# Reading twelve chunks of each gathering pass row by row from SyncE's queue, with a ring of six groups in the maximum

## What was changed

In each of the four passes three groups (12 chunks, 1,536 edges) are no longer gathered by GpSimd. TensorE transposes the row numbers of these groups at the start of the pass, and ScalarE writes them to SBUF as integers. SyncE then loads 16 of them at a time into registers and issues one DMA for each row, into a buffer of its own beside the ring. In `aggregate` it does so in one go, as far as its two buffers allow, for the groups 60, 120 and 180. In `both_sums` and in the maximum it issues eight rows after the block transfer of each group, for the groups 68, 132 and 196, and 70, 134 and 198. GpSimd goes on to the next group at these places, and TensorE waits for the rows of each such chunk. The maximum's ring grows from four groups to six, and one intermediate of `both_sums` becomes bf16.

```diff
@@ -762,18 +762,30 @@
             in_full(turn_of)
 
 
+def fetch_row(nc, engine, queue, known, nums, p, out, table):
+
+    if p % 16 == 0:
+        known[:] = nc.values_load_multi_w_load_instructions(
+            nums[:, p:p + 16], engines=[engine], min_val=0, max_val=table.shape[0] - 1,
+            skip_runtime_bounds_check_because="sort_edges cuts the rows of all edges and holes off at the last one")[1]
+    return queue.dma_start(out[p:p + 1, :], table[bass.ds(known[p % 16], 1), :])
+
+
 def both_sums(nc, g, h_dram, rows_dram):
 
     width = D + 1
+    by_hand = (68, 132, 196)
     OUT_GROUPS = CHUNKS[1] // GRP
     PER = [GRP // grain for grain in GRAIN]
     with ExitStack() as ctx:
         m = Mem(nc, ctx, "both")
         rows = m.sb("rows", [P, BODY, width])
         out_rows = m.sb("out_rows", [P, BODY, W_ROW])
+        hand_rows = m.sb("hand_rows", [P, 5, width])
+        nums = m.sb("nums", [GRP, len(by_hand), P], I32)
         hot = m.sb("hot", [P, BODY, P])
         out_hot = m.sb("out_hot", [P, BODY, P])
-        far = m.sb("far", [P, 2, GRP, P])
+        far = m.sb("far", [P, 2, GRP, P], BF16)
         ring_row = m.sb("ring_row", [P, BODY], I32)
         ring_end = m.sb("ring_end", [P, BODY, 2])
         sums = m.ps("sums", [P, 4, 512])
...
@@ -789,14 +803,35 @@
         def slot(n):
             return slice(n % RING * GRP, (n % RING + 1) * GRP)
 
+        def hand_at(n, q):
+            return hand_rows[:, (by_hand.index(n) * GRP + q) % 5, :]
+
+        def landings(n):
+            return 16 * GRP * sum(k % RING == n % RING and k not in by_hand for k in range(n + 1))
+
         @block.sync
         def _(sp):
+            known = []
+
+            def fetch(first, last):
+                for k in range(first, min(last, len(by_hand) * GRP * P)):
+                    c, r = divmod(k, P)
+                    n, q = by_hand[c // GRP], c % GRP
+                    if c >= 5 and r == 0:
+                        sp.wait_ge(summed, by_hand[(c - 5) // GRP] + 1)
+                    fetch_row(nc, mybir.EngineType.SP, sp, known, nums[q:q + 1, c // GRP, :], r, hand_at(n, q)[:, 0:D],
+                              h_dram.ap()).then_inc(hand_in[n][q], 16)
+
             for n in range(OUT_GROUPS):
                 if n >= RING:
                     sp.wait_ge(out_summed, n - RING + 1)
                     sp.wait_ge(kept, n - RING + 1)
                 sp.dma_start(out_rows[:, slot(n), :],
                              rows_at[:, n * GRP:(n + 1) * GRP, :]).then_inc(streamed[n % RING], 16)
+                if n == RING - 1:
+                    sp.wait_ge(numbered, 1)
+                if n >= RING - 1:
+                    fetch((n - RING + 1) * 8, (n - RING + 2) * 8)
 
         @block.scalar
         def _(act):
@@ -819,6 +854,8 @@
 
             for n in range(RING):
                 stage(n)
+            act.wait_ge(turned, 1)
+            nc.scalar.copy(nums[:], sums[0:GRP, 0:len(by_hand), 0:P]).then_inc(numbered, 1)
             for n in range(RING):
                 keep(n)
             for n in range(RING, GROUPS):
@@ -829,8 +866,11 @@
 
         @block.gpsimd
         def _(pool):
+            nc.gpsimd.memset(hand_rows[:, :, D:width], 1.0)
             nc.gpsimd.memset(rows[:, :, D:width], 1.0).then_inc(ready, 1)
             for n in range(GROUPS):
+                if n in by_hand:
+                    continue
                 pool.wait_ge(staged, n + 1)
                 for j in range(slot(n).start, slot(n).stop):
                     pool.indirect_dma_start(rows[:, j, 0:D], None, h_dram.ap(), bass.IndirectOffsetOnAxis(
@@ -838,6 +878,10 @@
 
         @block.tensor
         def _(pe):
+            for i, n in enumerate(by_hand):
+                last = nc.tensor.transpose(sums[0:GRP, i, 0:P], g.rec[0][:, n * GRP:(n + 1) * GRP, 0], g.ident[:])
+            last.then_inc(turned, 1)
+            pe.wait_ge(numbered, 1)
             pe.wait_ge(ready, 1)
             for n in range(GROUPS):
...
                 pe.wait_ge(hot_ready, n + 1)
-                pe.wait_ge(landed[n % RING], n // RING * (16 * GRP) + 16 * GRP)
+                if n not in by_hand:
+                    pe.wait_ge(landed[n % RING], landings(n))
                 for q in range(GRP):
                     j, unit, of = n % RING * GRP + q, n * PER[0] + q // GRAIN[0], q % GRAIN[0]
                     if of == 0 and unit >= 4:
                         pe.wait_ge(added, unit - 3)
-                    last = nc.tensor.matmul(sums[:, unit % 4, 0:width], hot[:, j, :], rows[:, j, :],
+                    if n in by_hand:
+                        pe.wait_ge(hand_in[n][q], 16 * P)
+                    last = nc.tensor.matmul(sums[:, unit % 4, 0:width], hot[:, j, :],
+                                            hand_at(n, q) if n in by_hand else rows[:, j, :],
                                             start=of == 0, stop=of == GRAIN[0] - 1)
                 last.then_inc(summed, 1)
 
@@ -909,6 +957,8 @@
     ring = 2 * RING
     body, groups, per = ring * GRP, CHUNKS[k] // GRP, GRP // GRAIN[k]
     ahead, slots = ring - 2, 16
+    by_sp = (60, 120, 180)
+    by_hand = by_sp
     with ExitStack() as ctx:
         m = Mem(nc, ctx, tag)
         rows = m.sb("rows", [P, body, width])
@@ -916,6 +966,10 @@
         ring_row = m.sb("ring_row", [P, body], I32)
         ring_end = m.sb("ring_end", [P, body])
         sums = m.ps("sums", [P, slots, 8 * 512 // slots])
+        hand_rows = g.big[:, 0:1 * 2 * GRP * width].rearrange("p (o b c w) -> p o b c w", o=1, b=2, w=width)
+        nums = m.sb("nums", [GRP, len(by_hand), P], I32)
+        hand_in = {n: [m.sem(f"hand_in_{n}_{q}") for q in range(GRP)] for n in by_hand}
+        turned, numbered = m.sem("turned"), m.sem("numbered")
         staged = m.sem("staged")
         hot_ready = m.sem("hot_ready")
         summed = m.sem("summed")
@@ -925,6 +979,25 @@
 
         def slot(n):
             return slice(n % ring * GRP, (n % ring + 1) * GRP)
+
+        def hand_at(n):
+            i = by_hand.index(n)
+            return hand_rows[:, i // len(by_sp), i % len(by_sp) % 2, :, :]
+
+        def landings(n):
+            return 16 * GRP * sum(k % ring == n % ring and k not in by_hand for k in range(n + 1))
+
+        @block.sync
+        def _(sp):
+            known = []
+            sp.wait_ge(numbered, 1)
+            for i, n in enumerate(by_sp):
+                if i >= 2:
+                    sp.wait_ge(summed, by_sp[i - 2] + 1)
+                for q in range(GRP):
+                    for p in range(P):
+                        fetch_row(nc, mybir.EngineType.SP, sp, known, nums[q:q + 1, i, :], p, hand_at(n)[:, q, :],
+                                  table).then_inc(hand_in[n][q], 16)
 
         @block.scalar
         def _(act):
@@ -933,10 +1006,15 @@
                     act.wait_ge(summed, n - ring + 1)
                 nc.scalar.copy(ring_row[:, slot(n)], g.rec[k][:, n * GRP:(n + 1) * GRP, word])
                 nc.scalar.copy(ring_end[:, slot(n)], g.rec[k][:, n * GRP:(n + 1) * GRP, end]).then_inc(staged, 1)
+                if n == 1:
+                    act.wait_ge(turned, 1)
+                    nc.scalar.copy(nums[:], sums[0:GRP, 0:len(by_hand), 0:P]).then_inc(numbered, 1)
 
         @block.gpsimd
         def _(pool):
             for n in range(groups):
+                if n in by_hand:
+                    continue
                 pool.wait_ge(staged, n + 1)
                 for j in range(slot(n).start, slot(n).stop):
                     pool.indirect_dma_start(rows[:, j, 0:words], None, table, bass.IndirectOffsetOnAxis(
@@ -944,14 +1022,22 @@
 
         @block.tensor
         def _(pe):
+            for i, n in enumerate(by_hand):
+                last = nc.tensor.transpose(sums[0:GRP, i, 0:P], g.rec[k][:, n * GRP:(n + 1) * GRP, word], g.ident[:])
+            last.then_inc(turned, 1)
+            pe.wait_ge(numbered, 1)
             for n in range(groups):
-                pe.wait_ge(landed[n % ring], n // ring * (16 * GRP) + 16 * GRP)
+                if n not in by_hand:
+                    pe.wait_ge(landed[n % ring], landings(n))
                 pe.wait_ge(hot_ready, n + 1)
                 for q in range(GRP):
                     j, unit, of = n % ring * GRP + q, n * per + q // GRAIN[k], q % GRAIN[k]
                     if of == 0 and unit % 2 == 0 and unit >= slots:
                         pe.wait_ge(added, unit - slots + 2)
-                    last = nc.tensor.matmul(sums[:, unit % slots, 0:width], hot[:, j, :], rows[:, j, :],
+                    if n in by_hand:
+                        pe.wait_ge(hand_in[n][q], 16 * P)
+                    last = nc.tensor.matmul(sums[:, unit % slots, 0:width], hot[:, j, :],
+                                            hand_at(n)[:, q, :] if n in by_hand else rows[:, j, :],
                                             start=of == 0, stop=of == GRAIN[k] - 1)
                 last.then_inc(summed, 1)
 
@@ -1824,14 +1910,21 @@
 
 
```

(73 more changed lines are left out.)

## What the kernel has to compute

```python
# layer 0: sums in both directions
a_in = jax.ops.segment_sum(feat_in[src] * iw[:, None], dst, num_segments=N)
a_out = jax.ops.segment_sum(feat_out[dst] * ow[:, None], src, num_segments=N)
...
# layers 1 and 3: one table of rows for each relation
msg = t[etype, src]
agg = jax.ops.segment_sum(msg, dst, num_segments=h.shape[0])
...
# layer 2: attention, with a maximum over the edges of a node
alpha = jax.nn.leaky_relu(s_i[dst] + s_j[src], 0.2)
m = jax.ops.segment_max(alpha, dst, num_segments=n)
a = jnp.exp(alpha - m[dst])
...
out = jax.ops.segment_sum(xj * a[:, :, None], dst, num_segments=n)
```

## The kernel as it stood

| | us |
|---|---|
| median of three runs | 7665.64 |
| lowest to highest | 7663.73 to 7666.51 |
| the profiled execution's own time | 7664.32 |
| its span | 7662.5 |
| GpSimd busy in the span | 5199.0 (68%) |
| TensorE matmul busy | 4476.4 (58%) |
| VectorE busy | 3600.2 (47%) |
| ScalarE busy | 1763.1 (23%) |

### One profiled run, no edit

The page is one execution under the profiler, slowest core; times in us unless marked ns, Lnnn a source line. Parts: engine busy times, 40 slices in busy tenths (PEclk is TensorE's granted clock), DMA queues, the critical chain, the costliest instruction groups (busy, mean ns, idle before and its releaser), DMA issues. The chain is left out here.

```text
span 7662.5 us, 69313 instructions
## 1 busy us (share of the span) xinstructions
PE 4476.4 (58%) x17029; PEld 2897.7 (38%) x17029; DVE 3600.2 (47%) x9205; ACT 1763.1 (23%) x7114; POOL 5199.0 (68%) x5610
## 2 busy tenths in 40 slices
PE   5003006565667777696555554777777786755554
PEld 2001004444445565544343332233325663343333
DVE  7002004444456667553333335555556785345555
ACT  0000001111134444321000004333325783100000
POOL 4777767777777777604777762777776881477775
PEclk7556557778789999998777777999999998877777
DMA  3002002222256666624333344777777884333333
GB/s 108 3 3 71 3 29 105 105 106 106 105 169 211 211 211 214 168 94 155 105 105 105 105 85 97 220 220 222 220 209 220 271 270 143 123 105 105 105 105 96
DMA packets 422269, 1037.18 MB, mean 135 GB/s; under 512 B 159964, under 2 KB 188160, under 8 KB 415234
## 3 DMA queue, kind: packets, MB, share of 16 engines
q0 software_dynamic: 223616, 552.46, 25.3%
q1 hardware_dynamic: 198274, 480.43, 19.7%
HBM read 716.22 MB, written 316.30 MB: 135 GB/s over the span
## 5 line engine op out<-in xcount | busy, mean ns | idle before, releaser
L942 POOL DMA_INDIRECT rel_rows<-relation_rows,rel_ring_row x1640 | 1556.4, 949 | 931.1 <-issue 492.2
L954 PE MATMUL rel_sums<-rel_rows,rel_hot 128*128 128x256 f32 x3280 | 1194.2, 528 | 902.9 <-DMA rel_rows<-relation_rows,rel_ring_row 902.8
L954 PEld LDWEIGHTS rel_sums<-rel_rows,rel_hot 128*128 128x128 f32 x3280 | 820.0, 262 | 1277.6 <-DMA rel_rows<-relation_rows,rel_ring_row 1130.6
L980 DVE TENSOR_TENSOR g_acc<-rel_sums,g_acc 128x256 f32 x1224 | 518.9, 424 | 1234.6 <-PE rel_sums L954 833.5
L1927 POOL DMA_INDIRECT nmax_rows<-messages,nmax_ring_row x832 | 786.4, 945 | 405.1 <-issue 252.2
L603 POOL DMA_INDIRECT records_by_dst<-sort_ring_rec,sort_ring_place x784 | 775.7, 989 | 316.2 <-issue 238.2
L759 POOL DMA_INDIRECT rows_by_src<-spread_rows,spread_ring_place x832 | 801.0, 963 | 271.4 <-issue 253.2
L836 POOL DMA_INDIRECT both_rows<-batch_normed,both_ring_row x832 | 789.1, 948 | 253.8 <-issue 247.7
L737 PE MATMUL spread_p_r<-g_big,spread_hot_t 128*128 x1664 | 578.6, 508 | 406.3 <-ACT spread_hot_t L672 320.5
L1975 DVE TENSOR_TENSOR g_big<-nmax_short,g_big 128x512 f32 x832 | 575.3, 692 | 475.8 <-PE nmax_short L1948 429.9
L1948 PE MATMUL nmax_short<-nmax_rows,g_ident_b 128*128 128x512 bf16 x2496 | 696.6, 389 | 0.0
(11 more groups left out here) (442 smaller groups left out, 6113.6 us busy)
## 6 DMA issues: line engine op xcount, KB each, us to landing
kept_rows<-nmax_rows SPq DMA_DIRECT2D x208, 536.0 KB, 3.6
g_big<-kept_rows SPq DMA_DIRECT2D x208, 536.0 KB
both_out_rows<-rows_by_src SPq DMA_DIRECT2D x202, 520.0 KB
att_local_row<-local_of_edge SPq DMA_DIRECT2D x52, 512.0 KB, 6.2
rel_rows<-relation_rows,rel_ring_row POOLq DMA_INDIRECT x1640, 2.8
relation_rows<-mix_table SPq DMA_DIRECT2D x25, 1024.0 KB
relation_rows<-fin_table SPq DMA_DIRECT2D x25, 1024.0 KB, 3.9
rows_by_src<-spread_rows,spread_ring_place POOLq DMA_INDIRECT x832, 2.4
```

The costliest lines, as they stand in the source:

```text
L942: pool.indirect_dma_start(rows[:, j, 0:words], None, table, bass.IndirectOffsetOnAxis(ap=ring_row[:, j:j + 1], axis=0)).then_inc(landed[n ...
L954: last = nc.tensor.matmul(sums[:, unit % slots, 0:width], hot[:, j, :], rows[:, j, :], start=of == 0, stop=of == GRAIN[k] - 1)
L980: nc.vector.tensor_tensor(at, sums[:, unit % slots, 0:width], at, ALU.add).then_inc(added, 1)
```

## A guess before measuring

GpSimd's gathers were taken to bound all four passes. From 7665.6 us, 59.8 for gathers and 12 for the ring come off and 6 is added: 7600 us, between 7580 and 7690; faster 0.76, same 0.06, slower 0.18.

## On the chip

Faster: a run takes 0.75% less time than it did.

The kernel takes 7606.93 us (median; 7604.95 to 7611.28) beside 7665.13 us for the kernel before: a ratio of 0.9925, with a 95% interval of 0.9914 to 0.9936. That is 58.2 us less.

A forecast was written before the change was run, and what follows sets the result against it.

The forecast's parts named there:

- The gathers taken from GpSimd: All four passes: 12 gathers fewer in each, 48 x 1.246 = 59.8 us off the path that ends these stages.
- The ring of six: Maximum: six groups should remove most of GpSimd's 14 us of three waits for a free slot; 12 us in the sum.
- The 6 us for the start of the passes: Start of passes: three transposes and a copy hide behind first gathers; 6 us allowed for them and imperfect catching up.
- SyncE's pace: SyncE's fetches in all passes: a row should cost 0.53 to 0.59 us, against a limit of about 0.58 us.
- a row of 0.70 us: SyncE's rows: 1,536 take 1,075 us, each pass grows about 110 us, time about 8100 us; chance of slower 0.18.

## Looking back

### Why the prediction was right, and which of its terms was not

**The gathers taken from GpSimd: right, and the main cause.** The prediction took GpSimd's gathers as what bounds all four passes, at 0.95 us of work and 0.30 us to the next one, and forecast 48 x 1.246 = 59.8 us for the 48 that the change takes away. The kernel went from 7665.13 to 7606.93 us, 58.2 us less. `both_sums` and the two relation passes became shorter by 14.5, 15.9 and 15.3 us, where 12 gathers are 15.0. A kernel in which GpSimd gathered those 36 chunks as well, while SyncE still fetched them row by row and TensorE used SyncE's copies, took 7650.94 us: 44.0 us came back of 44.9, and the three passes were within 0.2 us of what they were before. So the gain is GpSimd's time, and SyncE's transfers beside it were free in these passes.

**The ring of six: wrong.** The prediction read three waits of 14 us in all, of GpSimd for a slot of the maximum's ring, as a ring that is too small, and put 12 us to a ring of six. The ring of six alone took 7664.2 us beside 7664.82: nothing. The waits lay in the last seven groups of the pass, which are padding and fetch row 0 with every read. There, in the stretches read, the DMA engines were 0.86 to 0.99 busy and moved 125 to 143 GB/s, against 0.72 and 220 GB/s earlier in the pass; the groups landed 7.2 to 7.9 us apart after the change, where GpSimd needs 5.0 us to issue one. A larger ring lets GpSimd issue earlier into a queue that is already late. With 128 different rows for the padding the kernel before, with four groups, lost 17.2 us and all three waits. The step that failed is the one from the releaser's name (ScalarE, which stages a slot when it is free) to the cause: behind the slot stood a transfer (ScalarE itself had waited 8.4 to 10.3 us for the store of each of these slots), and whether a larger buffer helps depends on what fills it late.

**In the maximum the gathers' own 15 us came out as 10.4 of the pass.** GpSimd needed 27.8 us less there from its first gather to its last, but the pass became only 10.4 us shorter, because its end waits for the slow transfers of the padding. With different rows in the padding, before and after, the change is worth 1045.7 - 1031.1 = 14.6 us in this pass. Those rows shortened the pass by 18.1 us before the change and by 22.3 after it. What makes the slow end some 4 us dearer after the change was not taken apart. SyncE's stores, which lag a few groups and then go out together, are a candidate that was not tried.

**The 6 us for the start of the passes: not needed.** The prediction allowed 6 us for the transposes and the copy at the start of the passes and for imperfect catching up. `both_sums` and the two relation passes gave 14.5 to 15.9 us each for twelve gathers, and the time ahead of their first gathers grew by 1.0 us at the most. The two misses of the sum (12 us too much for the ring, 6 us too cautious here) partly cancelled: that 7600 came so close to 7606.93 is in part luck. The gathers alone, without the two, give 7665.1 - 59.8 = 7605.3.

**SyncE's pace: right, and the condition was a real one.** The prediction priced a fetched row at 0.53 to 0.59 us from other DMAs of the kernel, with 0.58 us as the limit, and named a row of 0.70 us as the way to a slower kernel. A row took 0.497 us in the relation passes: the DMA instruction of one row took 0.225 us, less than the 0.295 us of the small DMAs that the estimate used, and a load of 16 registers 1.23 us. In the maximum the register loads took 2.1 us, sixteen rows with two stores and one load took 10.0 us, and SyncE had no wait for 960 us. Without the stores that is 0.58 us a row with its share of the load, just the limit, so the margin there was nil. What happens past the limit was seen when the two relation passes fetched four groups each in this way: 8 gathers less for GpSimd in all, and 185 us more, since 2,048 rows at 0.497 us take 1,018 us, where GpSimd reaches the last of these groups after some 885 us (an estimate: 177 groups at 5.0 us), and TensorE waited 51 us in the mean for each of SyncE's eight groups. With a ring of four beside SyncE's rows the maximum took 8.1 us longer than with six in the profiled executions, and the kernel 5.2 us in the medians, whose ranges overlap: the larger ring is probably worth a little there, as a cover for SyncE's late stores.

### What to carry to other kernels

Work can be taken off a queue that bounds a pass by giving a small part of it to an idle queue, even where the part is done far less efficiently there (0.497 us for one row, against 1.25 us for 128 on GpSimd): what counts is that it is complete before its turn, so set the idle queue's time per piece against the time until each piece is wanted, not against the pass as a whole. Before a buffer is enlarged because an engine waits for a free slot, look at when in the pass the waits fall and what the transfers do at that time; if they are slow themselves, the wait only moves. Let padding read different rows: in the maximum that gave 17 us before the change and 24 us after it. The other three passes end on the same kind of padding with the same slow transfers. In the relation pass of layer 1 before the change the last rows landed up to 10.6 us after their issue, against 2.7 us in the middle of the pass, so by an estimate from these two numbers some 8 us could be had there; no run tried it.

### What the hardware showed that was not expected

Indirect gathers whose 128 reads all fetch the same row of 1,072 bytes, with the stores beside them, held the DMA engines busy at 0.86 to 0.99 while they moved 125 to 143 GB/s; with 128 different rows the same gathers and stores ran at 212 to 237 GB/s and a share of 0.66 to 0.74. In the relation pass of layer 1, without stores, the share rose from 0.36 to 0.94 over such padding while the rate fell from 105 to 79 GB/s. Why one repeated row is slower, no run here shows.

A load of 16 registers on SyncE took 1.17 us in `both_sums`, 1.23 us in the relation passes and 2.11 us in the maximum, although `both_sums` and the maximum have nearly the same DMA load (0.70 to 0.73 share). What makes the difference stays open.

The Trainium skill (DMA: Bandwidth & Descriptors, "Issuing engine by pattern") gives indirect transfers to GpSimd. Here plain DMAs with a row number in a register, from SyncE, gathered rows as well, at 0.497 us a row in the relation passes, where a gather by GpSimd takes 1.25 us for 128 rows. The measurement agrees with the table for the bulk of the work, and shows what the exception costs.
